# Three value tiles and three score products in turn 10 of the first stage, and parts stored singly for one load per stack

## The diff under test

The value products of three tiles and the first three score products stand in turn 10 of the first stage, ahead of the attention list, which starts at use 3 and tile 3. The norm of `u` is taken one turn later; one of the early projections moves from turn 8 to turn 7; the last turned tile goes to another bank. Each part of a projection is stored by itself as soon as it is there, into every slot of the stack layout that holds it, and each stack is read by one load in place of three. The weights of the first projection are centred one after the other as they land. The constants of the model that makes the order are changed too: the stack's arrival from 2000 to 0, VectorE's start from 1500 to 1000, and several costs.

```diff
+STACK_SLOTS = (((0, 3, 1), (3, 6, 2), (4, 5, 1)), ((2, 5, 1), (0, 6, 5), (1, 2, 1)))
...
-FIRST_STACKS = 2000
+FIRST_STACKS = 0
+EARLY_USES, EARLY_TILES = RING, 3
...
 PROJECTIONS = [(hf, c, w) for c in range(NC) for hf in range(NI) for w in range(2)]
 FIRST_TURN = NSTEP - 7
-PART_TURNS = {NT - 1: (0,), NT: (1, 2), NT + 1: (3,)}
+PART_TURNS = {NT - 1: (0, 1), NT: (2,), NT + 1: (3,)}
+CAST_LATE = {NT - 1: (0,), NT: (2,), NT + 1: (3,)}
+CAST_SOON = {NT: (1,)}
 SPLIT_TURNS = {NT: (0, 1), NT + 1: (2,), NT + 2: (3,)}
 
 
 MLP_LOADS = 6
-STACK_LOADS = 2 * MROWS
+STACK_LOADS = 2
...
-        spread = nc.dram_tensor("spread", (2, 3, NC, NG, HD, G * BANK), BF16, kind="Internal").ap()
+        spread = nc.dram_tensor("spread", (2, NC, SLOTS, NG, HD, G * BANK), BF16, kind="Internal").ap()
...
+        def turned_u(t):
+            return b8[2] if t == NT - 1 else PSUM_UT
...
             def load_stacks(unit):
                 g, c = UNITS[unit]
-                sp.wait_ge(parts_out[c][g * NI // NG], 32)
+                sp.wait_ge(parts_out[c][g * NI // NG], 16 * 2 * MROWS)
                 for w, stack in enumerate((q_stack, k_stack)):
-                    row = 0
-                    for copies in range(MROWS, 0, -1):
-
-                        if w == 0:
-                            src = spread[w, MROWS - copies, c, g].unsqueeze(1).broadcast_to([HD, copies, G * BANK])
-                        else:
-                            src = spread[w, 0:copies, c, g].rearrange("k d n -> d k n")
-                        place = stack[row:row + copies * HD, c, g, :, :] if w == 0 else stack[row:row + copies * HD, g, c, :, :]
-                        sp.dma_start(place.rearrange("p h n -> p (h n)"), src).then_inc(stacked[unit], 16)
-                        row += copies * HD
-
-            def store_parts(n):
+                    place = stack[0:KROWS, c, g, :, :] if w == 0 else stack[0:KROWS, g, c, :, :]
+                    sp.dma_start(place.rearrange("p h n -> p (h n)"), spread[w, c, :, g].rearrange("s d n -> d s n"))\
+                        .then_inc(stacked[unit], 16)
+
+            def store_part(n, k):
+
                 hf, c, w = PROJECTIONS[n]
-                sp.wait_ge(part1, n + 1)
-                sp.wait_ge(part2, n + 1)
-                sp.wait_ge(part3, n + 1)
-                sp.dma_start(
-                    spread.rearrange("w k c g d (h n) -> w c (g d h) k n", h=G)[w, c, hf * P:(hf + 1) * P, :, :],
-                    part[w][hf][:, :, c * BANK:(c + 1) * BANK]).then_inc(parts_out[c][hf], 16)
-
-            store_parts(0)
-            store_parts(1)
-            load_stacks(0)
+                sp.wait_ge((part1, part2, part3)[k], n + 1)
+                first, end, step = STACK_SLOTS[w][k]
+                copies = len(range(first, end, step))
+                slots = spread[w, c, first:end:step, hf * NG // NI:(hf + 1) * NG // NI, :, :]
+                sp.dma_start(slots.rearrange("s g d (h n) -> (g d h) s n", h=G),
+                             part[w][hf][:, k, c * BANK:(c + 1) * BANK].unsqueeze(1).broadcast_to([P, copies, BANK]))\
+                    .then_inc(parts_out[c][hf], 16)
+
+            for n in range(0, 2 * NI, 2):
+                for k in range(MROWS):
+                    store_part(n, k)
+                    store_part(n + 1, k)
+                if n == 0:
+                    load_stacks(0)
             load_stacks(1)
-            for n in range(2, 6):
-                store_parts(n)
-            load_stacks(2)
-            store_parts(6)
-            store_parts(7)
-
-            for un in range(NU):
+
+            def store_rows(un):
                 g, c = UNITS[un]
                 sp.wait_ge(mrows_ready, un + 1)
                 sp.dma_start(q_stack[KROWS:KROWS + MROWS, c, g, :, :],
                              mrows[:, un % 2, :]).then_inc(max_landed[un], 16)
-                for unit in ((3, 4), (5,), (6,), (7,), (), (), (), ())[un]:
+
+            for n, k in ((4, 0), (5, 0), (4, 1)):
+                store_part(n, k)
+            store_rows(0)
+            for n, k in ((4, 2), (5, 1), (5, 2)):
+                store_part(n, k)
+            load_stacks(2)
+            for n, k in ((6, 0), (7, 0), (6, 1)):
+                store_part(n, k)
+            store_rows(1)
+            load_stacks(3)
+            for n, k in ((7, 1), (6, 2), (7, 2)):
+                store_part(n, k)
+            load_stacks(4)
+
+            for un in range(NU):
+                if un >= 2:
+                    store_rows(un)
+                for unit in ((), (5,), (6,), (7,), (), (), (), ())[un]:
...
             def turn_u(t):
                 pe.wait_ge(u_ready, t + 1)
-                if t >= 1:
+                if t == NT - 1:
+                    pe.wait_ge(rest1, 2)
+                elif t >= 1:
                     pe.wait_ge(ut_ready, t)
                 for i in range(NI):
-                    last = nc.tensor.transpose(PSUM_UT[:, i * P:(i + 1) * P], u[:, t % 2, i * P:(i + 1) * P], ident)
+                    last = nc.tensor.transpose(turned_u(t)[:, i * P:(i + 1) * P], u[:, t % 2, i * P:(i + 1) * P], ident)
...
+                    if n in (4, 6):
+                        pe.wait_ge(vals_ready, n)
...
                 if t == 1:
+                    pe.wait_ge(rest1, 1)
+                if t == 2:
+                    pe.wait_ge(rest1, 3)
+                if t == EARLY_TILES:
                     pe.wait_ge(rest1, 2 * NI * NC)
...
+                if use < RING:
+
+                    pe.wait_ge(*((pt_ready, NT), (x1_ready, NT), (ut_ready, NT - 1))[use])
+                else:
                     if USES[use - RING][1] is None:
...
+                if 0 <= n - 3 < NT:
+                    project_o(n - 3)
+                if n == NT + 2:
+                    values(0)
+                if 0 <= n - 4 < NT:
+                    turn_u(n - 4)
+                if n == NT + 2:
+                    values(1)
+                    for use in range(EARLY_USES):
+                        use_ring(use)
+                    values(2)
+                if n == 0:
...
+                if 0 <= n - 4 < NT:
+                    scale_u(n - 4)
+                for part_n in CAST_SOON.get(n, ()):
+                    first_part(part_n)
...
-                    scale_u(n - 3)
...
+                for part_n in CAST_LATE.get(n, ()):
                     first_part(part_n)
-                for part_n in SPLIT_TURNS.get(n, ()):
-                    second_part(part_n)
+                if n == NT + 2:
+                    read_values(0)
+                    read_values(1)
+            read_values(2)
             nc.scalar.activation(std1[:, :], mv2[:, :, 1], ACT.Sqrt, bias=eps[:, 0:1]).then_inc(std1_ready, 1)
...
-            dve.wait_ge(ld_spec, 32)
-            rows_of_w = [src[:, o, :] for src in (w_q, w_kv) for o in range(NI)]
-            for n, row in enumerate(rows_of_w):
-                v = done.mark(nc.vector.bn_stats(stats[:, n, :], row))
-            need(v)
-            for n in range(2 * NI):
-                v = done.mark(nc.vector.bn_aggr(mv[:, n, :], stats[:, n, :]))
-            need(v)
-            for n, row in enumerate(rows_of_w):
-                nc.vector.tensor_scalar(row, row, mv[:, n, 0:1], None, ALU.subtract).then_inc(centered, 1)
+            for w, src in enumerate((w_q, w_kv)):
+                dve.wait_ge(ld_spec[w], 16)
+                for o in range(NI):
+                    v = done.mark(nc.vector.bn_stats(stats[:, w * NI + o, :], src[:, o, :]))
+                need(v)
+                for o in range(NI):
+                    v = done.mark(nc.vector.bn_aggr(mv[:, w * NI + o, :], stats[:, w * NI + o, :]))
+                need(v)
+                for o in range(NI):
+                    nc.vector.tensor_scalar(src[:, o, :], src[:, o, :], mv[:, w * NI + o, 0:1], None, ALU.subtract)\
+                        .then_inc(centered, 1)
...
+            for n in range(NT + 4):
+                if 0 <= n - 1 < NT:
+                    energy(n - 1)
+                if 0 <= n - 4 < NT:
+                    norm_u(n - 4)
+                if 0 <= n - 2 < NT:
+                    multiply(n - 2)
+                if 0 <= n - 1 < NT:
+                    unit(n - 1)
+                for part_n in SPLIT_TURNS.get(n, ()):
+                    rest_of(part_n)
+                if 0 <= n - 3 < NT:
+                    norms(n - 3)
+                if n == 3:
+                    spread_m()
+                if n == 5:
+                    for dst, src in ((ident_b, ident), (later_b, cst[:, C_LATER:C_LATER + P])):
+                        nc.vector.tensor_copy(dst[:, :], src).then_inc(masks_ready, 1)
+            dve.wait_ge(ld_mask, 16)
+            for use in range(EARLY_USES):
+                maxima(use)
...
```

More of the change, by code:

```diff
@@ L149, in attention_order @@
     pe = act = 0.0
-    dve = 1500.0
+    dve = 1000.0
     order = []
-    ring_free, landed, exp_done, weighed = {}, {}, {}, {}
```

(108 more changed lines are left out.)

## The program it belongs to

```python
# block 1: spectral mixing, 16 heads of 16
q, kv = x @ W_q.T, x @ W_kv.T
qf, kvf = unit(fft(q)), unit(fft(kv))           # unit length over each head
out = ifft(qf * cumsum(kvf, axis=1)).real @ W_o.T
# block 2
x = rmsnorm(h, ln1_w)
attn = causal_attention(x, Wq, Wk, Wv, Wo)      # 16 heads of 16
mod = 0.1 * tanh(attn @ A)
h2 = rmsnorm(h, ln2_w)
gate = silu(h2 @ W_in.T + mod * (h2 @ A) @ B)
return h + (gate * (h2 @ W_up.T)) @ W_down.T
```

## Baseline

| | |
|---|---|
| median of three runs | 289.27 us (287.55 to 290.17) |
| the profiled execution's own time | 286.87 us |
| span of its profile | 285.1 us, mean granted clock 0.994 |
| TensorE matmul busy | 262.9 us (92%) |
| VectorE busy | 191.8 us (67%) |
| ScalarE busy | 148.8 us (52%) |
| GpSimd busy | 33.0 us (12%) |
| chain that ended last | PE 65%, DVE 14%, issue 7%, ACT 7% |
| store of parts, 384 KB | 8 issues, 3.4 us from issue to landing |
| stack load, 192 KB piece (three pieces a stack) | 3.3 us (queries), 3.4 us (keys) |

### Profiler output for the unedited kernel

How to read it: one execution, slowest core, us unless ns; L and a number is a source line. 1 busy time by engine, 2 the same in 40 slices (tenths; PEclk the granted TensorE clock), 3 DMA queues, 4 the chain that set the end, 5 groups by cost and what they waited for, 6 DMA issues and landing times.

```text
span 285.1 us, 4760 instructions
## 1 busy us (share of the span) xinstructions
PE 262.9 (92%) x1613; PEld 151.8 (53%) x1613; DVE 191.8 (67%) x641; ACT 148.8 (52%) x257; POOL 33.0 (12%) x31
## 2 busy tenths in 40 slices
PE   0799978959999999999999999999999999999996
PEld 0656745524654433244433443333476777778996
DVE  2167988745888899889888989891566554345111
ACT  2134464544466714756697499988625564343000
POOL 0883211333301700000000000000000000000000
PEclk9999999988999999999999999999999999999999
DMA  6940000069487703750100000000000000000111
GB/s 167 356 162 0 1 2 1 24 195 272 128 249 186 216 0 98 239 187 2 31 5 0 2 3 2 0 2 2 1 2 0 1 0 2 0 0 2 55 39 55
DMA packets 13008, 19.17 MB, mean 67 GB/s; under 512 B 1896, under 2 KB 10056, under 8 KB 12984
## 3 DMA queue, kind: packets, MB, share of 16 engines
q1 hardware_dynamic: 12984, 18.87, 22.2%
HBM read 14.37 MB, written 4.19 MB: 65 GB/s over the span
## 4 chain that ended last, share of the span: by engine, by line
PE 65%; DVE 14%; issue 7%; ACT 7%; SPq 3%; DMA 2%; POOL 1%; DVEq 0%; ACTq 0%; POOLq 0%
PE pair L819 12%; PE bank L722 10%; PE pv L763 10%; PE pair L737 9%; PE bank L865 8%; PE pair L662 3%; DMA region_e<-in_fwk_t 2%; PE pair L743 2%; DVE junk L1223 2%; PE pv L819 2%; ACT region_a L1003 2%; SPq L484 1%; POOL region_e L1070 1%; PE pair L698 1%; PE pair L829 1%
## 5 line engine op out<-in xcount | busy, mean ns | idle before, releaser
L1223 DVE CUSTOM_DVE_ANT_0 junk<-bank,cst 128x512 bf16<-128x512 f32 (+1 forms) x192 | 95.9, 554 | 11.3 <-PE bank L722 11.0
L1003 ACT ACTIVATE region_a<-pair 128x1024 f32<-128x1024 f32 (+3 forms) x96 | 73.6, 809 | 29.7 <-PE pair L743 21.0
L722 PE MATMUL bank<-k_stack,q_stack 96*128 96x512 bf16 (+1 forms) x192 | 51.8, 329 | 0.3 <-DVE mpart L1223 0.2
L737 PE MATMUL pair<-q_stack,k_stack 99*128 99x512 bf16 (+3 forms) x192 | 49.5, 327 | 1.4 <-ACT region_a L1003 1.3
L763 PE MATMUL pv<-region_a,vals 128*32 128x512 f32 (+3 forms) x384 | 40.8, 497 | 0.1
L722 PEld LDWEIGHTS bank<-k_stack,q_stack 96*128 96x128 bf16 x192 | 16.6, 97 | 38.0 <-DVE mpart L1223 26.1
L737 PEld LDWEIGHTS pair<-q_stack,k_stack 99*128 99x128 bf16 x192 | 17.4, 98 | 17.7 <-ACT region_a L1003 9.0
L743 PE MATMUL pair<-later_b,ident_b 128*128 128x128 bf16 x128 | 25.1, 219 | 0.0
L865 PE MATMUL bank<-w_down_hi,hidden 128*128 128x256 f32 x128 | 22.9, 283 | 0.0
L1046 ACT ACTIVATE vals<-pair 128x512 f32<-128x512 f32 x16 | 9.5, 597 | 21.9 <-PE pair L829 21.9
L865 PEld LDWEIGHTS bank<-w_down_hi,hidden 128*128 128x128 f32 x128 | 19.6, 189 | 0.0
(11 more groups left out here) (143 smaller groups left out, 402.4 us busy)
## 6 DMA issues: line engine op xcount, KB each, us to landing
spread<-region_c SPq DMA_DIRECT2D x8, 384.0 KB, 3.4
q_stack<-spread SPq DMA_DIRECT2D x8, 192.0 KB, 3.3
k_stack<-spread SPq DMA_DIRECT2D x8, 192.0 KB, 3.4
x_t<-in_xt SPq DMA_DIRECT2D x2, 512.0 KB, 7.8
region_b<-in_x SPq DMA_DIRECT2D x2, 512.0 KB, 9.0
q_stack<-spread SPq DMA_DIRECT2D x8, 128.0 KB, 3.0
k_stack<-spread SPq DMA_DIRECT2D x8, 128.0 KB, 3.1
region_c<-in_wdown_t SPq DMA_DIRECT2D x2, 512.0 KB, 4.4
```

Of the source, the lines that this page charges most:

```text
L722: nc.tensor.matmul(bank[use % RING][:, 0:keys], q_stack[0:KROWS, c, g, j, i % QT * P:(i % QT + 1) * P], k_stack[0:KROWS, g, k, j, 0:keys], ...
L737: last = nc.tensor.matmul(pair[m % 2][:, e, 0:BANK - q0], k_stack[0:KROWS + MROWS, g, b // QT, j, b % QT * P:(b % QT + 1) * P], q_stack[0: ...
L1003: nc.scalar.activation(probs[:, m % PRING, :, 0:columns], pair[m % 2][:, :, 0:columns], ACT.Exp, scale=HD ** -0.5).then_inc(exp_ready, 1)
L1223: nc.vector.tensor_tensor_reduce(junk[:, use % RING, 0:keys], bank[use % RING][:, 0:keys], cst[:, mask:mask + keys], 1.0, LOWEST, ALU.add, ...
```

## Timing with the edit

Change in run time: +1.4%.

The change made the kernel slower: 292.25 us (median of 11 runs, 290.57 to 294.0) against 289.27 us for the kernel before (median of 11 runs). The ratio is 1.0135, with a 95% interval from 1.0101 to 1.0169: small, but clear of the scatter. The forecast was 284.3 us. The profiled execution took 291.83 us, with a span of 290.0 us and a mean granted clock of 0.982.

The account below looks back on a forecast made before the run. VectorE was taken to pace the steady turns, TensorE the last turns and attention. 3.7 us moved, less about 1 us waiting, plus 0.5 to 1 us clock and 1.5 to 2 us turns, made about 5 us: 284.3 us, range 280.5 to 288.5.

Parts of the forecast that it names:

- The new norm order saves 1.5 to 2 us over about five turns: First stage, steady turns: taking u's norm a turn later removes VectorE's 0.36 us wait per turn for ScalarE's root.
- Splitting the first weights saves little: Start of the first stage: splitting the weights' preparation saves little, because what follows waits for later loads and GpSimd.
- TensorE waits some 3 us for the first stack in turn 10, and part of the slow clock may return: Turn 10: TensorE reaches the score products near 57 us, the stack lands at 60 to 61; the slow clock may follow.
- The forecast's terms for the stack: First stack: parts end 2 to 3 us before 56.6; add about 3 us last store, 1 us issue, 3.3 us load.
- The first stage and turn 10 bring about 5 us: Before attention: 3.7 us moved out, less about 1 us waiting, 0.5 to 1 us slow clock, 1.5 to 2 us turns.
- Attention is bound by TensorE, so it keeps nearly all of it: Attention: TensorE is busy 37.04 of 38.40 us, so nearly all of the about 5 us gain survives.
- Slower if the doubled stores delay the first stack by 6 us, at 292 us: Strongest opposite case: stack 6 us or more late, TensorE stands in turn 10; slower by over 1% had chance 0.09.

## Afterwards

### Why the prediction was wrong

- **What made the kernel slower is the order of SyncE's transfer queue.** SyncE issues the transfers one by one and stops where it has to wait. In the changed kernel, at 292.25 us against 289.27, the last stores of parts 4 and 5 and the two stack loads of attention's unit 2 stand behind the transfer of unit 0's maxima rows. The small load of the matrix B stands, with the stacks of units 3 and 4, behind the rows of unit 1. With unit 2's transfers moved ahead of unit 0's rows, B moved ahead of the stacks of units 3 and 4, and everything else of the change kept, the kernel took 282.62 us, 2.0% less than the kernel before on the same chip (288.27 us; interval 1.5% to 2.5%). With only unit 0's rows moved behind the stack it took 286.79 us, with only B moved 287.57 us. In ratios to the kernel before: 1.0135 for the change, 0.9949 and 0.9959 with one move, 0.980 with both. So each place cost about 5 us, and the two together turned a gain into the loss. The kernel before, given the bad place of unit 2's stack alone (and of the stores around it), took 298.72 us.

- **"The new norm order saves 1.5 to 2 us over about five turns": right.** Four turns took 18.56 us before (27.26 to 45.82, by VectorE's reduction of squares) and 16.95 us after (27.28 to 44.23). The wait for ScalarE's root that the forecast named stood in three of these four turns, 0.36 us each, 1.1 us together; the other 0.5 us was not taken apart.

- **"Splitting the first weights saves little": right.** TensorE's first product starts at 5.85 us and not 8.01, but GpSimd, which waits for a later load before it, starts the running sum no earlier (22.16 us against 21.81).

- **"TensorE waits some 3 us for the first stack in turn 10, and part of the slow clock may return": too dark.** It waited 1.40 us (1.35 to 1.79 us in the three other kernels with this first stage), the clock stayed at 1.00, and the first projection behind it took 1.96 us where it took 2.79 us before. The forecast's terms for the stack add to 60.9 to 61.9 us and not to the 60 to 61 it gives. Its error was in the parts: it had them 2 to 3 us earlier, they ended 4.3 us earlier (52.29 against 56.6), and the stack was used 7.1 us behind them, close to the 7.3 us it had added. TensorE came at 57.95 us, not at 57.

- **"The first stage and turn 10 bring about 5 us": right in size, in part by luck.** The first exponential pair's product starts at 78.36 us and not at 82.98, 4.6 us earlier. Counted from VectorE's reduction in the fourth turn, it starts after 51.1 to 51.5 us in four kernels with the new first stage and after 55.7 and 55.1 us in two with the old. But the terms came out otherwise. The 1.6 us of the turns were gone at the last tile, whose first projection starts 0.3 us later than before (61.53 against 61.24), as the tile stood behind the products put ahead of it and the wait. From there to the first pair the changed kernel needs 16.83 us and not 21.74. The faster clock behind the wait is no effect of the change that these runs show: a kernel with the old first stage and the same wait of 2.50 us took 1.96 us for the same projection, with the clock at 1.00.

- **"Attention is bound by TensorE, so it keeps nearly all of it": the step that failed.** It was read from TensorE's busy share in the kernel before, 37.04 us of the 38.40 from 81.6 to 120 us. That share says that no transfer was late there; it does not say that none becomes late when the queue is written anew and the work starts earlier. After the change it was 31.88 us. TensorE waited 3.42 us before unit 2's first score product, with the clock at 0.70 and 0.63 in the 5 us after it. The lead of 4.7 us at unit 0's rows was a lag of 0.9 us at unit 1's. The order could be read in the diff: the queue stops for the rows of unit 0 ahead of three stores. The trace after shows what it cost: their parts had been there since 70.0 us, and the queue went on at 75.62. With the two places mended the step holds, as 5.4 us of lead were left at unit 3 of 5.3 at unit 0.

- **The second stall was not in the forecast at all.** B landed late, so GpSimd's split of it into parts ran at 102.96 to 109.53 us, over the moment at which VectorE reduces unit 2's maxima. Two operations of 0.17 and 0.18 us took 0.92 and 2.01 us and ended within 0.04 us of GpSimd's. TensorE stood 2.75 us, and the clock was 0.50, its lower level of 1.2 GHz, from 110 to 116 us. The Trainium skill, page "SBUF — State Buffer", section "SBUF: two separate sides", says that VectorE and GpSimd share one pair of ports as an exclusive lock, held for the whole instruction, and that a VectorE operation with two SBUF inputs needs it against a GpSimd operation that reads SBUF. The trace agrees: the two stretched operations have two SBUF inputs, while VectorE's maxima, which have one in PSUM and one in SBUF, kept 0.69 us each beside the same work of GpSimd. The trace of the kernel before had a warning of it: an operation of 0.16 us with two SBUF inputs took 0.94 us there at 55.69 us and ended with GpSimd's.

- **"Slower if the doubled stores delay the first stack by 6 us, at 292 us": the right time for a wrong reason.** The wait for the first stack was 1.40 us, and with all doubled stores in place and the queue mended the kernel took 282.62 us. The bytes may have a share in both stalls. The 64 KB of B took 7.7 us from issue to use, and 7.2 us with unit 0's rows moved; 2.1 us when issued ahead of the stacks of units 3 and 4; and 3.1 us in the kernel before, where it stood behind these stacks too, but they had been issued in smaller pieces over the 7.4 us ahead of it. The Trainium skill, page "DMA: Bandwidth & Descriptors", section "Queues, rings and completion order", says that on each DMA engine the descriptors of a queue are consumed in ring order. The direction of these numbers agrees with that. How much of it is the doubled bytes and how much the place was not measured.

### What to carry to other kernels

A queue that issues transfers is an engine with an order of its own: for each wait in it, list what stands behind, and ask whether that is ready earlier and needed sooner. Before a lead is carried over to the next stage because an engine is busy there, follow each input of that stage back to its issue with the new times. A small load whose arrival starts work on GpSimd needs a place too: here 64 KB, issued in the wrong place, cost about 5 us (292.25 us, and 287.57 us with it moved). And a time that comes out right as a sum should be checked term by term: in the first stage several terms missed and made up for each other.

### What the hardware showed that was not expected

- A stall cost more than its length. The kernel with both places mended needs 9.31 us between the first two units' rows (83.79 - 74.48) and the changed kernel 14.11: 4.8 us for a wait of 3.42 us. From unit 1's rows to unit 3's it is 26.63 us (110.42 - 83.79) against 31.62: 5.0 us for a wait of 2.75 us. The slow clock behind each is enough for the rest: an estimate from windows and clocks gives 1.7 us for the first (2 us at 0.70, 3 us at 0.63) and 3.0 us for the second (6 us at 0.50).
- The same wait had a slow clock behind it in one execution and none in another. TensorE waited 2.49 us for the last turned tile in the kernel before, and its next projection took 2.79 us. With the same first stage, in the kernel whose stores and stack were moved later, it waited 2.50 us and the clock stayed at 1.00:

```profile
61.73 0.44 PE L649 MATMUL bank<-cst,region_d 128*128 128x128 f32 x2 [2.50 <-ACT region_d L917]
62.72 1.96 PE L665 MATMUL pv<-u_t,region_e 128*128 128x512 f32 x4 [0.55 <-ACT u_t L922]
```

- The stores of 24 single parts have twice the bytes. Between 60 and 66 us the DMA share was 1.05 at 339 GB/s, and TensorE was busy 5.67 of 6 us all the same.
- In the kernel before, holding four stores and one stack back behind the rows cost 10.5 us (298.72 - 288.27), with a wait of 5.62 us. The clock was 0.66 from 90 to 100 us, by the same estimate 3.4 us. Which part of the rest is what was not taken apart.
